# A selective scan's gate product ahead of a state's scans, and its sums one product later

## The diff under test

Two edits. SUM_LAG goes from 3 to 4 products, so that TensorE's step n sums products 2n - 4 and 2n - 3 rather than 2n - 3 and 2n - 2. And VectorE's gate product of the chunk before, which came behind the scans of state 1, now stands between the drive of state 1 and its scans. A step's other parts keep their order; every instruction is still executed as often as before.

```diff
--- before.py
+++ after.py
@@ -126,8 +126,8 @@
                     body(b, c, b == 0 and c == 0, b == BATCH - 1 and c == CHUNKS - 2)
 
 
-        SUM_LAG = 3
-        SKIP_AT, PROJECT_AT, FINISH_AT = 1, 3, 5
+        SUM_LAG = 4
+        GATE_AT, PROJECT_AT, FINISH_AT = 1, 3, 5
         SILU_AT, SILU_GATE_AT, BC_AT, HIGH_AT, REMAINDER_AT, MIDDLE_AT, LOW_AT, DT_AT = 2, 3, 4, 5, 6, 7, 7, 7
         SOFTPLUS_AT, LOG_AT, DELTA_AT, DU_AT = 8, 9, 10, 12
         CONV_AT = [9, 9, 10, 11, 12, 13, 14, 15]
@@ -588,6 +588,8 @@
                             dve.tensor_tensor(drives, du[:, par, :, :],
                                               slots[:, s % 2, DT - 1:DT, :].broadcast_to([128, DT, T]),
                                               ALU.mult).then_inc(drive_ready, 1)
+                        if n == GATE_AT and k:
+                            apply_gate(k - 1, 1 - par)
                         for dt in range(DT):
                             dve.wait_ge(decay_ready, s * DT + dt + 1)
                             if pooled(s):
@@ -603,8 +605,6 @@
                         if not final:
                             front_step(k + 1, 1 - par, n)
                         if not (first and par == 0):
-                            if n == SKIP_AT:
-                                apply_gate(k - 1, 1 - par)
                             if n == FINISH_AT:
                                 finish(k - 1)
```

## The computation

```python
xc = silu(conv1d(xs) + conv_b)             # 256 inner channels, 4096 positions
delta = softplus(dt_r @ dt_proj_w.T + dt_proj_b)
A = -exp(A_log)                            # 16 states
def step(hprev, inp):
    dt_t, B_t, C_t, x_t = inp
    dA = exp(dt_t[:, :, None] * A)
    hn = dA * hprev + (dt_t * x_t)[:, :, None] * B_t[:, None, :]
    y = einsum('bdn,bn->bd', hn, C_t)
    return hn, y
y = ys + xc * D
y = y * silu(zg)                           # the gate
out = y @ out_proj_w.T + x
```

## Where the time went without the edit

| what | value |
|---|---|
| time, median of 3 runs | 1243.74 us (1239.22 to 1248.92) |
| profiled execution, span of its slowest core (6) | 1244.4 us |
| spans of all 8 cores | 1220.3 to 1244.4 us |
| granted TensorE clock, slowest core / core 0 | 0.897 / 0.931 |
| VectorE busy, core 6, 104 to 530 us | 386.41 us of 426 |
| GpSimd busy, same stretch | 379.37 us of 426 |
| TensorE busy, same stretch | 354.23 us of 426 |
| ScalarE busy, same stretch | 210.99 us of 426 |
| gate products (`mb_skip`), first and last start | 103.9 and 530.6 us |

### Its profile

How to read it: one execution, slowest core, us unless ns; L and a number is a source line. 1 busy time by engine, 2 the same in 40 slices (tenths; PEclk the granted TensorE clock), 3 DMA queues, 4 the chain that set the end, 5 groups by cost and what they waited for, 6 DMA issues and landing times. The chain is left out here.

```text
span 1244.4 us, 17226 instructions; the slowest of 8 cores (1220.3 to 1244.4 us)
## 1 busy us (share of the span) xinstructions
PE 1077.0 (87%) x6134; PEld 561.3 (45%) x6134; DVE 977.0 (79%) x967; ACT 699.3 (56%) x1198; POOL 511.2 (41%) x434
## 2 busy tenths in 40 slices
PE   6988897878787878769997899786789999999997
PEld 2333333323332322248886444442245555555553
DVE  0898989898989899923554889543989999999990
ACT  5654545464645452313554024612439999999997
POOL 0796979898989798900000011103530000000000
PEclk9787779898999888865999799788989999999999
DMA  5342323233433343321223700000320000000000
GB/s 147 85 86 70 105 85 104 84 105 82 105 86 104 85 104 95 83 45 18 36 36 45 228 1 1 0 0 1 91 62 2 2 10 2 1 10 1 10 2 9
DMA packets 62237, 69.27 MB, mean 56 GB/s; under 512 B 34683, under 2 KB 37448, under 8 KB 61512
## 3 DMA queue, kind: packets, MB, share of 16 engines
q1 hardware_dynamic: 61512, 68.04, 22.0%
q10 hardware_dynamic: 640, 0.13, 0.1%
HBM read 57.65 MB, written 3.67 MB: 49 GB/s over the span
## 5 line engine op out<-in xcount | busy, mean ns | idle before, releaser
L255 POOL TENSOR_TENSOR mb_weighted<-mb_states,mb_c_row 128x512 f32<-128x512 f32 x256 | 320.7, 1282 | 54.2 <-PE mb_y L456 34.5
L456 PE MATMUL mb_y<-mb_weighted,mb_ident 128*128 128x512 f32 x512 | 282.8, 671 | 39.3 <-POOL mb_weighted L255 38.3
L1802 DVE TENSOR_REDUCE at_unit_max<-at_shared 128x1 f32<-128x1024 f32 x256 | 294.7, 1216 | 10.6 <-PE at_shared L1682 9.9
L1601 ACT ACTIVATE at_probs<-at_scores 128x512 f16<-128x512 f32 x512 | 274.7, 605 | 17.9 <-PE at_scores L1710 10.9
L600 DVE TENSOR_TENSOR_SCAN mb_states<-mb_decay,mb_states,mb_slots 128x512 f32<-128x512 f32 x154 | 188.8, 1268 | 7.3 <-ACT mb_decay L333 0.4
L456 PEld LDWEIGHTS mb_y<-mb_weighted,mb_ident 128*128 128x128 f32 x512 | 104.8, 211 | 176.9 <-POOL mb_weighted L255 89.1
L1710 PE MATMUL at_scores<-at_q_stack,at_k_stack 97*128 97x512 f16 x512 | 184.1, 382 | 0.1
L1721 PEld LDWEIGHTS at_out<-at_v_stack,at_probs 128*128 128x128 f16 x2048 | 115.6, 97 | 101.0 <-ACT at_probs L1601 31.0
L1682 PE MATMUL at_shared<-at_k_stack,at_q_stack 96*128 96x512 f16 x512 | 155.4, 386 | 3.4 <-DVE at_unit_max L1802 2.6
L333 ACT ACTIVATE mb_slots<-mb_delta,mb_A 128x512 f32<-128x512 f32 x80 | 52.0, 682 | 188.2 <-DVE mb_states L600 188.1
L1721 PE MATMUL at_out<-at_v_stack,at_probs 128*128 128x65 f16 x2048 | 143.4, 193 | 5.0 <-ACT at_summed L1608 4.3
(11 more groups left out here) (215 smaller groups left out, 1346.6 us busy)
## 6 DMA issues: line engine op xcount, KB each, us to landing
mb_c_row<-bc_rows SPq DMA_DIRECT2D x128, 256.0 KB, 3.6
mb_b_row<-bc_rows SPq DMA_DIRECT2D x40, 256.0 KB, 4.2
at_k_stack<-at_k_parts SPq DMA_DIRECT2D x24, 128.0 KB, 2.3
x<-fr_outbuf SPq DMA_DIRECT2D x16, 128.0 KB, 2.2
dk_xpad<-x SPq DMA_DIRECT2D x16, 128.0 KB
ak_sin<-in_sin_table SPq DMA_DIRECT2D x1, 2048.0 KB, 9.1
ak_cos<-in_cos_table SPq DMA_DIRECT2D x1, 2048.0 KB, 13.6
image<-mb_outbuf SPq DMA_DIRECT2D x120, 16.0 KB, 2.7
```

The source lines that it names most:

```text
L255: pool.tensor_tensor(weighted[:, n % 2, dt, :], states[:, dt, n, :], c_sb[:, s % C_ROWS, :], ALU.mult).then_inc(weighted_ready, 1)
L456: pe.matmul(y_ps[:, dt, :], ident_sb[:, :], weighted[:, n % 2, dt, :], start=False, stop=n == STATES - 1).then_inc(summed, 1)
L1601: last = act.activation(probs[:, g % PROBS, j * T:(j + 1) * T], bank, ACT.Exp)
L1802: dve.tensor_reduce(unit_max[:, blk % 2, q_tile, span:span + 1], shared[:, bank, :], AX.X, ALU.max).then_inc(freed[bank], 1)
```

## Expected

The prediction took VectorE to be nearly full in the scan, with about 4.6 us a chunk of idle time to win. Gains minus losses gave 1.4 us, 10 us over seven chunk boundaries: 1233 us, range 1221 to 1244.

## Timing with the edit

New time over old: 1.022, so slower.

| kernel | median | span of core 0, profiled | span, mean of 8 cores | start of the last gate product, mean of 8 cores |
|---|---|---|---|---|
| before | 1241.48 us | 1220.7 us | 1225.5 us | 527.7 us |
| changed | 1265.94 us | 1264.3 us | 1251.3 us | 554.6 us |

The ratio is 1.022, with an interval of 1.0162 to 1.0278. It leaves out one execution of the changed kernel (1344.51 us) in which the cores were granted a lower clock than in the others. The kernel became slower by 24.5 us by the medians, about 27 us by the ratio, where 10 us less had been forecast. All of it arises in the scan: the last gate product starts 26.9 us later, and the layers behind it take within 1 us of what they took, in the mean of the cores.

The account below looks back on a forecast made before the run.

Parts of the forecast that it names:

- VectorE's 1.48 us wait for state 3's row goes: At a chunk's start, TensorE fills state 3's row before anything needing the gate product, so VectorE's 1.48 us wait should go.
- State 4's wait stays mostly: VectorE's 0.74 us wait for state 4's row mostly stays, as diagonal products, sums and gate matmuls still lie ahead.
- State 15's wait shrinks: The 1.86 us before state 15's drive, after TensorE waits for GpSimd, shrinks in about every second chunk: 0.7 us a chunk.
- The gate product waits 0.5 us: Right behind state 1's drive, the gate product waits for TensorE's six sum matmuls: about 0.5 us of new idle time.
- GpSimd loses one product of slack: GpSimd, which also waits for earlier sums in the scan, gets one product less of slack: a loss of 0.3 us.
- No work is added or removed: For the whole change, the prediction claimed that it neither adds nor removes work.
- Sum, 1.4 us a chunk: Net gain in the scan: 1.5 + 0.7 - 0.5 - 0.3 = 1.4 us a chunk, 10 us over seven chunk boundaries.
- The way to the other side, 1255 us: GpSimd waits for same-step sums, losing 1 us or more in many steps; near 1255 us. Slower by over 1%: chance 0.09.
- Over nine tenths busy: The prediction's reading of GpSimd's load in the scan, given in its case for a slower kernel.

## Review

### Why the prediction was wrong

**The main cause.** The changed kernel took 1.022 of the time before because VectorE's product du = delta * conv_out, once a chunk, went from 1.57 us to 7.30 us in 44 of 56 cases (seven in the scan of each of the eight cores). It reads both inputs from SBUF, as GpSimd's products do, and in these traces the two don't run at the same time: in those 44 cases the du product ends only after GpSimd has run out of work, five instructions later. With one of its inputs taken from PSUM (another value of the same size, behind the same waits), it took 1.20 us and the kernel 0.990 of before; with a wait that only made GpSimd pause for it, it took at most 2.44 us and the kernel 0.995.

The Trainium skill, in "SBUF — State Buffer", section "Who interferes with whom", says that a VectorE instruction with two SBUF inputs contends with a GpSimd instruction that reads SBUF; the same page, in "SBUF: two separate sides", says that whichever of them starts first gets the shared ports for the whole instruction, and the other blocks. The traces agree that they contend: a du product that gets in stretches GpSimd's next instruction from 1.27 to 2.28 us, and one with a PSUM operand is never held. If it had to wait for one GpSimd instruction, the du product would lose at most about 1.3 us, an estimate from the 1.27 us that such an instruction takes here. It lost 6.1 us, over five GpSimd instructions on end, and the measurement decides.

**Why the change set it off.** It is GpSimd's place, not the gate product's. With the sums one product later, and the gate product left where it was, the lockout was there and the time 1.010 of before; with the gate product moved and the sums left alone, there was none, and the time was 0.979. These are GpSimd's last waits ahead of a du product, on core 0 of the kernel before (du product at 269.67) and of the changed one (at 290.40):

```profile
255.40 2.49 POOL L255 TENSOR_TENSOR mb_weighted<-mb_states,mb_c_row 128x512 f32<-128x512 f32 x2 [0.36 <-DVE mb_states L600]
```

```profile
264.24 4.95 POOL L255 TENSOR_TENSOR mb_weighted<-mb_states,mb_c_row 128x512 f32<-128x512 f32 x4 [1.76 <-PE mb_y L456]
```

Before, GpSimd catches up with the scans once more, 14.3 us ahead of the du product, and the du product comes 0.40 to 0.46 us ahead of GpSimd's next instruction; it then got in at that point every time. With the later sums GpSimd doesn't catch up: its last wait, for a sum, lies 26.2 us ahead, and it comes to the end of state 11's products 0.8 us later against the du product. So the du product comes 0.02 to 0.09 us ahead of its next instruction. There it mostly loses, and having lost once it mostly loses again until GpSimd has a gap.

**Point by point.**

- *VectorE's 1.48 us wait for state 3's row goes, by the later sums.* It did (1.35 us before, in the mean of 40 chunks, the third to the seventh of each core, as all means below), and with the later sums alone it went too. But so it did with the early gate product alone, as TensorE sums the first product during the scans of state 1. Either edit buys this gain, and both together buy it once.
- *State 4's wait stays mostly.* It doubled, from 1.05 to 2.14 us a chunk. The later sums stand behind a row that waits for the scans, TensorE idled 3.8 us before it, and then did them at a granted clock of 0.50. With the early gate product alone the clock stayed at 1.00 there, and the wait was gone.
- *State 15's wait shrinks, in every second chunk, worth 0.7 us a chunk.* It had stood in 27 of the 40 chunks, 1.11 us a chunk, and was gone in all, by the later sums: with the early gate product alone it stayed.
- *The gate product waits 0.5 us.* It waited 0.96 us a chunk, up to 2.72. With both edits and one operand of the du product from PSUM it was 0.02 us, so its size hangs on the collision.
- *GpSimd loses one product of slack, worth 0.3 us a chunk.* This is the step that failed. The price was put on GpSimd's waits alone, and not on what its new place does to an instruction of VectorE: 5.7 us more in each locked-out du product. "No work is added or removed" holds for the 967 instructions, not for their time. Without the lockout the lag had its price too: with the early gate product in both, a lag of 4 took 0.990 and a lag of 3 took 0.980 of before.
- *Sum, 1.4 us a chunk.* In the seven chunks of the changed kernel (of 40, from the third on) in which the du product was not locked out for 7.3 us, a chunk took 60.4 us against 62.0 before, 1.5 us less, 0.4 of it from a du product of 1.20 instead of 1.57 us. With the operand from PSUM on both sides it was 59.99 against 61.41 us, 1.4 less. That the sum came out is in part luck, as its terms missed both ways: more won at state 15, more lost at state 4. The term it lacked was 5.7 us the other way, in most chunks.
- *The way to the other side, 1255 us, by GpSimd's lateness in many steps.* It had the right engine and the right edit. But the loss did not come in many steps of 1 us; it came in one instruction a chunk, which GpSimd kept out by being busy, not by being late for anybody. "Over nine tenths busy" was read too high as well: GpSimd's 379.37 us of 426 are 0.89.

The sign of it was there before the change: the du product took 1.57 us where the equally large drive took 1.21, and GpSimd's next instruction took 2.28 us where the others took 1.27. A collision was there already, and cheap only because of 0.4 us of phase.

### What to carry to other kernels

When two operations of one size differ in time on VectorE, as 1.57 and 1.21 us here, ask which of them reads two SBUF tensors while GpSimd is busy, and how long GpSimd runs without a gap: that stretch, not one instruction, is what a shift of the phase can cost. This kernel was freed of the lockout by one PSUM operand, and by a wait that puts a gap in GpSimd's work where it is needed; the added wait won 2.7%. And try the halves of a change apart: the early gate product alone won 2.1%, the later sums alone lost 1.0%, and both together lost 2.2%.

### What the runs showed of the hardware that was not expected

- A locked-out VectorE product waited through five changes of GpSimd instructions (1.23 us apart) and started only when GpSimd went idle: 7.31 us instead of 1.20.
- Whether it gets in is a matter of a few hundredths of a microsecond. When it came 0.40 us or more ahead of GpSimd's next instruction it got in at that change, in all 112 cases of the kernel before and of the one with the early gate product alone. When it came 0.01 to 0.10 us ahead, it took 1.20 us at times, 2.4 us at others, and 7.3 us in most: 44 of 56 in the changed kernel. What decides among these three was not isolated and stays open.
- TensorE came back from 3.77 us of idling, in the changed kernel, with a granted clock of 0.50, and two matmuls took 1.91 us; back from 1.61 us, with the early gate product alone, it had 1.00, and two took 1.02 to 1.13 us.
- The one that wins stretches the other: GpSimd's 1.27 us instruction takes 2.28 us when a 1.20 us du product got in ahead of it.
